# Moving two gathers of the last chunk behind a later scatter, and taking up its node types late

### What is the reference?

```python
gate = silu(edge_attr @ W1.T + b1) @ W2.T + b2
gate = gate + sum(emb[z[src]] * (emb[z[dst]] @ adaptW.T), -1)   # z: node types
cw   = where(dist < 6, 0.5 * (cos(pi * dist / 6) + 1), 0)
mj   = node_mult[dst]
msg  = gate * h[dst] * (cw * mj)[:, None]
agg  = segment_sum(msg, src) / clip(segment_sum(mj, src), 1e-8)[:, None]
y    = layernorm(h + agg) * gamma + beta
out  = layernorm(h + y)
```

### Which lines change?

Gathers 194 and 195, the last two of chunk 48, are left out of the spreading and issued behind the scatter of chunk 45; the other 142 behind the first 52 are spread over the same 45 turns by the same formula. The types of chunk 48 are taken up within chunk 48 itself and no longer at the start of chunk 47. The last two turns of ScalarE and TensorE are written out in a new order: the one-hot and the pair product of chunk 48 come behind the evacuations and the group products of chunks 46 and 47.

```diff
+LATE = 2
...
             spread = NCH - TAIL
+            many = NT - LATE
             for c in range(NCH):
                 scatter(c)
                 if c < spread:
-                    for g in range(first + (NT - first) * c // spread, first + (NT - first) * (c + 1) // spread):
+                    for g in range(first + (many - first) * c // spread, first + (many - first) * (c + 1) // spread):
+                        gather(g)
+                elif c == spread:
+                    for g in range(many, NT):
                         gather(g)
...
+            def last_turns():                      # ScalarE
+
+                c = NCH - 1
+                compare(c, c, (0, 1))
+                layer(c, c)
+                compare(c, c, (2,))
+                gates(c - 1, c - 1)
+                compare(c, c, (3,))
+                evacuate(c - 2, c - 2)
+                evacuate(c - 1, c - 1)
+                one_hot(c, c)
+                gates(c, c)
+                evacuate(c, c)
...
-                if more:
+                if f < NCH - 2:                    # VectorE, in chunk()
                     partner(c + 1, f + 1)
...
+                if not more:
+                    partner(c, f)
+                    compare(c, f, 1)
...
-                compare(c, f, 1)
+                if more:
+                    compare(c, f, 1)
...
+            def last_turns():                      # TensorE
+
+                c = NCH - 1
+                layer1(c, c)
+                group(c - 2, c - 2)
+                layer2(c, c)
+                lookup(c, c)
+                group(c - 1, c - 1)
+                spread(c, c)
+                pairs(c, c)
+                group(c, c)
```

More of the change, by code:

```diff
@@ L569, in _ @@
             layer(0, 0)
-            for c in range(NCH - 1):
+            for c in range(NCH - 2):
                 turn(c, c)
-            turn(NCH - 1, NCH - 1, more=False)
-            evacuate(NCH - 1, NCH - 1)
+            last_turns()
             nc.scalar.activation(spare[:, :], eps[:, :], ACT.Sqrt)
@@ L1056, in _ @@
             lookup(0, 0)
-            for c in range(NCH - 1):
+            for c in range(NCH - 2):
                 turn(c, c)
-            turn(NCH - 1, NCH - 1, more=False)
-            group(NCH - 1, NCH - 1)
+            last_turns()
             def begin(k, f):
```

### What did one profiled run look like?

One profiled execution on the slowest core, in us unless ns is written; L12 is line 12 of the kernel. 1 busy time (PEld: TensorE's weight loads), 2 busy tenths in 40 slices (PEclk: granted clock), 3 DMA queues, 4 the chain that ended last, 5 costly groups with the idle time before them and its releaser, 6 DMA issues.

```text
span 861.7 us, 13890 instructions
## 1 busy us (share of the span) xinstructions
PE 639.7 (74%) x3490; PEld 502.2 (58%) x3490; DVE 708.9 (82%) x2424; ACT 472.8 (55%) x1316; POOL 711.5 (83%) x544
## 2 busy tenths in 40 slices
PE   0576887666866877757578758487628999999996
PEld 0466777665755766757577657476613555555553
DVE  5583999898889988979897768487938999999995
ACT  0545554454444454545454434244206999999996
POOL 7777888888888888888888888878659999999993
PEclk9986665777578666766865556656559999999999
DMA  7996544444434444434444434332244555555532
GB/s 244 413 412 200 89 93 81 87 88 86 89 62 79 85 89 87 88 64 92 72 87 88 88 52 72 67 69 17 11 112 137 200 192 192 192 187 191 196 119 116
DMA packets 76103, 107.44 MB, mean 125 GB/s; under 512 B 36978, under 2 KB 55938, under 8 KB 74242
## 3 DMA queue, kind: packets, MB, share of 16 engines
q1 hardware_dynamic: 40416, 95.55, 32.7%
q0 software_dynamic: 34496, 10.06, 15.9%
q10 hardware_dynamic: 1122, 1.04, 0.4%
HBM read 62.32 MB, written 44.29 MB: 124 GB/s over the span
## 4 chain that ended last, share of the span: by engine, by line
POOL 42%; PE 22%; issue 15%; DMA 13%; DVE 6%; ACT 1%; POOLq 0%; DVEq 0%; SPq 0%; ACTq 0%
POOL sums L458 26%; POOL arena L444 14%; DMA sums<-arena 11%; PE ps L1095 7%; PE ps L1075 7%; PE ps L1090 7%; PE ps L1074 2%; DVE arena L721 1%; DMA arena<-in_table,arena 1%; DVE ps L704 1%; POOL arena L476 1%; DVE ps L765 1%; DVE ps L782 0%; DVE arena L737 0%; DVE ps L734 0%
## 5 line engine op out<-in xcount | busy, mean ns | idle before, releaser
L458 POOL DMA_INDIRECT sums<-arena x196 | 309.2, 1578 | 69.1 <-issue 58.6
L444 POOL DMA_INDIRECT arena<-in_table,arena x196 | 194.3, 991 | 59.8 <-issue 50.9
L1025 PE MATMUL ps<-arena 128*128 128x196 bf16 x784 | 130.6, 357 | 59.2 <-ACT arena L516 59.0
L1038 PEld LDWEIGHTS ps<-arena 128*128 128x128 f32 x980 | 160.4, 251 | 13.8 <-DVE arena L811 5.5
L1038 PE MATMUL ps<-arena 128*128 128x50 f32 x980 | 154.0, 328 | 5.4 <-DVE arena L811 5.4
L1025 PEld LDWEIGHTS ps<-arena 128*128 128x128 bf16 x784 | 109.3, 144 | 72.7 <-ACT arena L516 65.1
L516 ACT ACTIVATE arena<-arena 128x512 bf16<-128x512 int32 x196 | 130.0, 716 | 27.3 <-DMA arena<-in_attr 14.5
L543 ACT ACTIVATE arena<-ps,arena 128x48 f32<-128x48 f32 x196 | 60.5, 389 | 92.1 <-issue 84.1
L523 ACT ACTIVATE arena<-ps,arena 128x512 bf16<-128x512 f32 x49 | 33.6, 686 | 139.1 <-PE ps L983 139.1
L581 ACT ACTIVATE arena<-ps,rs 128x48 f32<-128x48 f32 x536 | 106.9, 337 | 0.0
L721 DVE SCALAR_TENSOR_TENSOR arena<-arena 128x128 f32<-128x128 int32 x196 | 99.7, 545 | 0.0
(11 more groups left out here) (115 smaller groups left out, 1120.0 us busy)
## 6 DMA issues: line engine op xcount, KB each, us to landing
sums<-xc SPq DMA_DIRECT2D x14, 1400.0 KB
out<-arena SPq DMA_DIRECT2D x45, 408.0 KB, 2.4
xc<-in_x SPq DMA_DIRECT2D x44, 408.0 KB, 4.5
arena<-in_src_row SPq DMA_DIRECT2D x49, 256.0 KB, 3.3
arena<-sums SPq DMA_DIRECT2D x45, 225.0 KB, 2.6
arena<-sums SPq DMA_DIRECT2D x45, 200.0 KB, 2.5
arena<-in_attr SPq DMA_DIRECT2D x49, 80.0 KB, 4.0
arena<-in_table,arena POOLq DMA_INDIRECT x196, 4.2
```

Of the source, the lines that this page charges most:

```text
L444: pool.indirect_dma_start(tg[r][:, t, :], None, table, bass.IndirectOffsetOnAxis(ap=cols[:, g:g + 1], axis=0)).then_inc(s_tg[r], 16)
L458: pool.indirect_dma_start(sums, bass.IndirectOffsetOnAxis(ap=idx[r][:, t:t + 1], axis=0), agg[q][:, t, :], None, compute_op=ALU.add).then_ ...
L1025: last = mm(p_look[g][:, b * ZW:(b + 1) * ZW], above[f % 2][:, k, t * P:(t + 1) * P], zdiff[:, k, :], start=(k == 0), stop=(k == ZK - 1))
L1038: last = mm(p_agg[:, k * S:(k + 1) * S], mk[:, o:o + P], rhs[:, t, :], start=(t == k), stop=(t == C - 1))
```

### How fast was the old version?

| | before |
|---|---|
| median of 3 runs | 864.62 us (864.52 to 866.86) |
| profiled execution: time, span | 863.94 us, 861.7 us |
| busy: PE, DVE, ACT, POOL | 74%, 82%, 55%, 83% |
| scatters L458 on POOL | x196, 309.2 us, mean 1578 ns |
| gathers L444 on POOL | x196, 194.3 us, mean 991 ns |
| share of the chain that ended last: POOL L458, DMA sums<-arena, POOL L444 | 26%, 11%, 14% |

### What was predicted before the run?

GpSimd's scatters and gathers were taken to set the pace late in the edge stage. Against 13.7 us lost stood 2.5 won; about 11.5 us more was expected, giving 876 us, 8 times in 10 between 872.5 and 879.

### Faster or slower?

New time over old: 1.0114, so slower.

| | after |
|---|---|
| median of 4 runs | 874.24 us (873.81 to 875.11); before, beside it, 864.57 us |
| ratio to before | 1.0114, 95% interval 1.0099 to 1.0129: slower |
| profiled execution: time, span | 874.18 us, 872.0 us |
| busy: PE, DVE, ACT, POOL | 75%, 81%, 54%, 82% |
| scatters on POOL, now L459 | x196, 309.5 us, mean 1579 ns |

A forecast was written before the change was run, and what follows sets the result against it.

The forecast's parts named there:

- The ring: Late edge stage: scatter of chunk c-2 waits for its ScalarE evacuation, behind chunk c's node types; 10.9 us gather to scatter.
- The sum of the forecast: End of the edge stage: 13.7 us lost at scatters 44 and 45 against 2.5 won; about 11.5 us more expected.
- What is won by two gathers less ahead: GpSimd before the scatter of chunk 44: two gathers of 1.28 us each leave that time, worth about 2.5 us.
- The end of the stage: Scatter 46 follows at about 10.5 us; the rest up to the first fetch stays bound by scatter after scatter.
- The other side: Node rows of chunks 46 and 47 do not hold up their ring; 862.1 us; chance of faster 0.05.

### Why was the prediction right?

The forecast was 876 us, slower, by a later arrival of gathers 187 and 191; measured were 874.24 us, and the cause is the one named. **The main cause: the formula that spreads the gathers was given 142 instead of 144 to spread over the same 45 turns, so the last gathers of chunks 46 and 47 (numbers 187 and 191) were issued one group of scatters later, and the scatters of chunks 44 and 45 waited 6.96 and 6.91 us for evacuations that stand behind the types of chunks 46 and 47.** On a chip where the kernel before took 865.33 us, that kernel with only this new deal took 875.95 us; with the late order of the last chunk and gathers 194 and 195 still behind scatter 45, but the old deal put back for all others, 862.0 us; with the late order alone, 865.01 us. Many earlier gathers slipped by a turn as well; that cost nothing that the traces show, since scatter 42 came at 560.64 us and before at 561.52.

- *The ring.* The forecast counted 10.9 us from the issue of the last gather to the scatter that waits for it, and 7.5 us of scatter issue ahead of it. It gave 18.2 us from scatter 43 to 44 and 19.5 from 44 to 45; the trace has 590.01 - 572.00 = 18.01 and 609.23 - 590.01 = 19.22. Before, the same distances were 11.36 and 12.58, so the loss is 13.3 us, forecast 13.7. From the gather to its scatter the trace has 10.51 us for gather 187 and 10.38 for 191, so the ring was counted 0.4 to 0.5 us too long.
- *The sum of the forecast.* Added as they stand, 7.5 + 10.9 and, with 1.3 for the issue of one more gather, 7.5 + 1.3 + 10.9 make 18.4 and 19.7 us, not 18.2 and 19.5. The steps as written (13.7 lost, 2.5 won, and 0.8 for a scatter 46 that follows after 10.5 instead of 9.66) make 12.0 us, not the 11.5 that were forecast. These two slips brought the forecast nearer to the measured time; that is luck.
- *What is won by two gathers less ahead.* Forecast 2.5 us. In the traces scatter 43 starts 3.12 us earlier than before, but at scatter 42 the lead was only 0.88, and the rest is not the gathers', of which three stand between scatters 42 and 43 in both kernels: before, scatter 43 waited 2.10 us for the last transfer of scatter 42, which took 6.95 us with a load of 792 KB issued 1.37 us behind it; in the changed kernel that load came later, and the transfer took 3.12 us. That the 3.12 us lie near 2.5 is luck. A clearer measure of the gathers: with the old deal and only gathers 194 and 195 moved, scatter 45 follows 44 by 10.08 instead of 12.58 us, 2.50 less, and the median is 3.0 us below that of the late order alone (862.0 and 865.01). The two profiled executions differ by only 0.2 us from scatter 42 to the first fetch (74.65 and 74.83), so the whole gain rests on the medians.
- *The end of the stage.* Forecast was about 10.5 us from scatter 45 to 46; it was 10.67, against 9.66 before: 1.0 us lost. From scatter 46 to the first fetch 28.04 us were needed instead of 28.96, 0.9 won. The forecast left out this small gain.
- *The sum in the traces:* 13.29 - 3.12 + 1.01 - 0.92 = 10.26 us at the first fetch, 647.94 against 637.68. The medians differ by 9.7 us. The output stage behind the fetch takes 224.06 and 224.02 us.
- *The other side,* that the ring of chunks 46 and 47 does not bind and 862.1 us are left, 2.5 us less, is what the kernel with the old deal and only gathers 194 and 195 moved came to: 862.0 us, 3.3 less than 865.33. The gain is there once those two gathers keep their places.
- *TensorE's clock.* The mean granted clock fell from 0.762 to 0.744 in the profiled executions, but the late order alone ran at 0.739 and lost no time. It isn't the cause.
- *Left open:* with gather 187 alone put back behind scatter 42 the kernel took 872.21 us, where about 867.5 us were expected. The wait at scatter 44 fell from 6.96 to 1.83 us as the cause demands. From scatter 42 to the first fetch the trace has 4.0 us less than in the changed kernel, of 6.7 expected: the gather was taken up after 4.89 instead of 2.55 us, beside a load of 792 KB, and 0.9 us were lost at the last scatter, behind 20 matmuls that took 4.40 instead of 2.81 us at a granted clock of 0.50 instead of a mean of 0.83. Why that execution was 2.4 us later at scatter 42 already isn't known.

On the trace's reading of a gather: the gather row of 187 is 1.02 us long, while its rows were taken up 2.55 us after its start. The Trainium skill, page "Perfetto Trace Analysis", section "DMA Instruction — SWDGE (GPSIMD)", says that the end of such a row is the end of descriptor generation and not of the data movement; the trace agrees, by these 1.02 and 2.55 us. The page "DMA: Bandwidth & Descriptors" of the Trainium skill, section "Anatomy of one DMA — SWDGE (gpsimd) path", gives about 2.0 us plus the bytes at 436 GB/s for one DMA. For the 25.6 KB of a gather (128 rows of 50 floats) that is an estimate of 2.06 us by that page; the trace's 2.55 us, which include the start of the take-up, are 0.5 us above it, the 4.89 us beside the 792 KB load 2.8 us.

### What carries over to other kernels?

When items leave a list that a formula spreads over a loop, look up where each remaining item lands, above all the last ones: their distance to their consumer is the quantity that matters, and here one group later cost 6.6 us each for two chunks while the gathers removed were worth 2.5 us. Follow the ring from a transfer through the in-order engines to the operation that gates the next transfer, and compare its length with the period; here a ring of 10.5 us was hidden while a full group of scatters and its gathers lay between the gather and the scatter that waits for it, and bare without that group. In the kernel before, at scatter 46, where the group between had no gathers, a wait of 2.46 us for the evacuation showed already. A test that keeps the new idea and puts the old spacing back tells the idea from its side effect in one run.

### What did the runs show of the hardware?

A gather of 128 rows took 2.55 us from the start of its issue to its take-up with no large load under way (579.50 to 582.05 in the changed kernel), and 4.89 us where a load of 792 KB had been issued 0.86 us ahead of it (573.73, 574.59 and 579.48 in the kernel with 187 put back). The DMA issues of that kernel, 560 to 585 us, give 5.0 us to landing for the load:

```profile
xc<-in_x SPq DMA_DIRECT2D x1, 792.0 KB, 5.0
```

Gather 187, the last of chunk 46, stands behind scatter 42 in four of the six kernels. There it started 0.86 to 2.17 us behind that load and was taken up later than in the two others, where it stands behind scatter 43:

| kernel | 187 started behind the load, us | taken up after, us |
|---|---|---|
| changed, 187 put back behind scatter 42 | 0.86 | 4.89 |
| changed, but all gathers as before | 1.49 | 4.44 |
| changed, but gathers up to 193 as before | 2.16 | 3.84 |
| before | 2.17 | 3.81 |
| changed | 7.15 | 2.55 |
| before, with the new deal of the gathers | 7.75 | 2.51 |

The last transfer of scatter 42 shows the same: 6.95 us before and 7.00 us in the changed kernel with gathers up to 193 as before, where the load was issued 1.4 us behind it, against 3.12 us in the changed kernel and 3.10 us in the kernel before with the new deal, where it came 6.1 and 5.7 us behind. The load was in no run moved by itself, so that it is what slowed them is likely and not shown.
